# Query tiles of the last head group of a top-k attention in falling order of size

**Trace summary.** One profiled execution on the slowest core, in us unless ns is written; L12 is line 12 of the kernel. 1 busy time (PEld: TensorE's weight loads), 2 busy tenths in 40 slices (PEclk: granted clock), 3 DMA queues, 4 the chain that ended last, 5 costly groups with the idle time before them and its releaser, 6 DMA issues. The chain is left out here.

```text
span 846.7 us, 18016 instructions
## 1 busy us (share of the span) xinstructions
PE 681.6 (81%) x5942; PEld 373.0 (44%) x5942; DVE 642.9 (76%) x1906; ACT 482.7 (57%) x1020; POOL 446.3 (53%) x800
## 2 busy tenths in 40 slices
PE   5973896588887997997898898898798798846992
PEld 4752473243443443443444444444344344632671
DVE  4378131797999999999999999999999992784231
ACT  4346133377765776676676676676676677253231
POOL 4406575075888876555455455455555541016663
PEclk9985899689999999999999999999999999976996
DMA  8900511466000521400300310210120003301514
GB/s 244 339 2 32 146 49 35 139 196 109 2 2 2 122 90 57 81 1 2 73 10 2 67 16 1 60 23 2 45 38 2 2 2 101 101 7 46 146 41 121
DMA packets 48755, 54.06 MB, mean 64 GB/s; under 512 B 4997, under 2 KB 37813, under 8 KB 48405
## 3 DMA queue, kind: packets, MB, share of 16 engines
q1 hardware_dynamic: 45268, 46.37, 21.3%
q0 software_dynamic: 3392, 6.51, 2.4%
HBM read 27.52 MB, written 19.84 MB: 56 GB/s over the span
## 5 line engine op out<-in xcount | busy, mean ns | idle before, releaser
L1797 DVE MAX8 top<-W1s 128x8 f32<-128x1024 f32 (+7 forms) x256 | 194.4, 759 | 8.9
L1094 ACT ACTIVATE W2s<-PS 128x512 f32<-128x512 f32 x288 | 168.9, 595 | 49.6 <-PE PS L1156 46.8
L1799 DVE MATCH_REPLACE8 W1s<-top,W1s 128x1024 f32<-128x1024 f32 (+7 forms) x256 | 190.1, 742 | 0.0
L1156 PE MATMUL PS<-arena 128*128 128x256 bf16 (+7 forms) x896 | 180.8, 282 | 1.9 <-DMA arena<-in_L_attn_a_W_k_dram 1.9
L1812 DVE CUSTOM_DVE_ANT_0 larger<-PS,GAIN 128x512 bf16<-128x512 f32 (+7 forms) x256 | 108.6, 448 | 23.2 <-PE PS L1156 12.5
L1156 PE MATMUL PS<-W2s,VA 128*9 128x128 f32 x2304 | 110.7, 275 | 12.2 <-ACT W2s L1094 11.2
L1102 ACT ACTIVATE GAIN<-PS 128x512 f32<-128x512 f32 (+4 forms) x176 | 91.4, 519 | 37.5 <-DVE mx L1812 23.8
L1156 PE MATMUL PS<-ident_b,BIAS 128*128 128x512 bf16 x288 | 110.7, 384 | 2.3 <-ACT W2s L1094 2.0
L1156 PEld LDWEIGHTS PS<-arena 128*128 128x128 bf16 (+1 forms) x896 | 85.4, 109 | 47.2 <-issue 3.0
L698 POOL DMA_INDIRECT BACK<-arena x74 | 70.4, 951 | 39.7 <-issue 21.7
L817 POOL CAST mh<-mx 128x4 bf16<-128x4 f32 x64 | 12.9, 201 | 132.4 <-DVE mx L1812 132.1
(11 more groups left out here) (205 smaller groups left out, 1188.8 us busy)
## 6 DMA issues: line engine op xcount, KB each, us to landing
arena<-stacks SPq DMA_DIRECT2D x32, 192.0 KB
W1s<-in_L_ffn_W_dram SPq DMA_DIRECT2D x2, 2048.0 KB, 8.9
big<-big SPq DMA_DIRECT2D x32, 128.0 KB, 2.4
stacks<-arena SPq DMA_DIRECT2D x8, 384.0 KB, 2.9
XS<-arena SPq DMA_DIRECT2D x2, 1290.0 KB, 13.7
XNI<-BACK SPq DMA_DIRECT2D x8, 256.0 KB, 3.9
stacks<-arena SPq DMA_DIRECT2D x8, 256.0 KB, 3.3
arena<-XS SPq DMA_DIRECT2D x14, 129.0 KB, 2.8
```

The costliest lines, as they stand in the source:

```text
L1094: act.activation(PROB[n % 4], PS[:, 4 + n % 2, :], ACT.Exp, scale=HD ** -0.5).then_inc(prob_ready, 1)
L1156: return pe.matmul(out_, lhsT, rhs, start=start, stop=stop, skip_group_check=True)
L1797: dve.max(top8[:, :], kv).then_inc(top_step, 1)
L1799: dve.match_replace(kv, top8[:, :], kv, TAKEN).then_inc(top_step, 1)
```

**Timings so far.**

- median of 3 runs: 854.29 us (849.95 to 855.67)
- profiled execution: its time, its span: 849.51 us, 846.7 us
- busy TensorE matmul, VectorE, ScalarE, GpSimd: 681.6, 642.9, 482.7, 446.3 us
- VectorE `top` (L1797 and L1799): 194.4 + 190.1 us
- VectorE `row_max` (L1812): 108.6 us
- granted clock of TensorE, whole execution: 0.938

**Task.**

```python
match_gate = sigmoid(einsum('bqhd,bkhd->bhqk', q_I, k_I) + gate_bias)
importance = repeat(w * match_gate, hpi, axis=1)        # 4 indexer heads, 4 heads under each
...
_, top_idx = top_k(imp_sel, k_limit)                    # keep k_t of them, causal
...
scores = einsum('bhqd,bhkd->bhqk', q, k) / sqrt(hd) + bias
attn = softmax(scores, axis=-1)
o = einsum('bhqk,bhkd->bhqd', attn, v)
```

**Change tried.** The last head group takes its eight query tiles as 7, 6, 5, 4, 3, 2, 1, 0 and no longer as 7, 5, 3, 1, 6, 4, 2, 0. The other seven groups keep their order. The instructions are the same in number and shape; their order, and the bank plan worked out from it, differ.

```diff
 ORDER = [7, 5, 3, 1, 6, 4, 2, 0]
-ORDER_LAST = [7, 5, 3, 1, 6, 4, 2, 0]
+ORDER_LAST = [7, 6, 5, 4, 3, 2, 1, 0]
 
 UNITS = [(n, qt) for n in range(PAIRS) for qt in (ORDER if n < PAIRS - 1 else ORDER_LAST)]
```

**Effect.** Change in run time: +0.47%.

| | before | falling order |
|---|---|---|
| median of 20 runs each | 851.28 us (848.47 to 855.67) | 855.13 us (851.86 to 858.03) |
| ratio, 95% interval | | 1.0047 (1.0034 to 1.006) |
| profiled execution: its time, its span | 849.51 us, 846.7 us | 857.19 us, 855.4 us |

What follows compares the result with a forecast made beforehand. The end of the units was taken as TensorE's start of slot 60, held back by VectorE, plus its work from there. +5 - 0.4 - 0.6 = +4 us on 854.3 gave about 858 us, range 852 to 862.5.

Steps and rivals of the forecast that it cites:

- The main cause: Before slot 60: VectorE must first do tops of units 57 to 59, 18 blocks for 12, delaying TensorE's start there.
- The size of the shift: Start of slot 60: six more blocks cost VectorE 6.4 us; TensorE starts some 5 us later than 671 us.
- The step down to 5 us: Ahead of slot 60: TensorE may run one or two us ahead of VectorE, so 6.4 us becomes some 5.
- from slot 60 on TensorE alone sets the time: From slot 60 to the end of the units: the end is TensorE's start there plus its work from there.
- the shorter emptying: After slot 63: 10 key blocks instead of 16, at 1.1 us each; the six blocks move into slots 60 to 63.
- The rival: Slots 60 to 63 absorb the moved blocks; only the emptying counts, 6.6 us, giving 847.7 us; no separate chance given.
- -0.4 us for the row maxima: TensorE from slot 60 on: 21 blocks of row maxima where there were 22, saving perhaps 0.4 us.
- -0.6 us for less idle time: TensorE after its later start of slot 60: a little less idle time, entered in the sum as -0.6 us.

**Why the prediction was right.**

The prediction was 858 us, 852 to 862.5, from a base of 854.3, that is +4 us; 855.13 us was measured, on a base of 851.28 us. Point by point:

- The main cause. The falling order puts larger tiles into units 57 to 59 (tiles 6, 5, 4 for 5, 3, 1: 18 key blocks for 12), and VectorE, which sets the pace there, must take their top 32 keys before the pipeline comes to slot 60. TensorE meets the large units' scores and values only from slot 60 on, and from there it is full. So its start, not the length of the emptying, moves the end. With the passes of these three units narrowed to the old 12 blocks, and the falling order kept, the stretch from the output of unit 46 to that of unit 63 fell from 121.81 to 115.07 us, under the 117.68 us of the kernel before, and the kernel took 850.05 us where the kernel before took 850.47 beside it.
- The size of the shift. The forecast was that VectorE comes 6.4 us later to slot 60 and that TensorE starts some 5 us later; measured 6.14 and 4.72 us. The 6.4 us were worked out from single passes, 0.13 us a block and pass. The step down to 5 us was an estimate, that TensorE may run one or two us ahead of VectorE; it measured 6.14 - 4.72 = 1.42 us. That TensorE waits there for what VectorE frees was right as well: 6.1 of its 6.8 us of idle time between 650 and 680 us ended with an instruction of VectorE, 3.6 of them with row maxima.
- The forecast that from slot 60 on TensorE alone sets the time held in the falling order: with six more blocks of tops in units 61 to 63, the same stretch took 121.81 us, unchanged, with VectorE busy 9.62 of 10 us between 700 and 710 us.
- The forecast that the shorter emptying does not pay held: after the output of unit 59 the last four units took 12.68 us where they had taken 17.79, which is 5.11 us less and not 6 x 1.1 = 6.6, and the whole was longer nevertheless. The rival, that the six blocks saved would count in full (847.7 us), failed, and in an order half way, 7, 6, 4, 2, 5, 3, 1, 0 (three blocks fewer in the emptying), the stretch was 119.05 us and not 114.4.
- Mis-sized: the terms for what comes after the start of slot 60, -0.4 us for the row maxima and -0.6 us for less idle time, -1.0 us together. They measured -0.59 us, as the sum of a gain that was about twice the forecast and a loss that was not foreseen. The rows are TensorE's work from the output of unit 55 to that of unit 63: before, in the falling order, and in the falling order with TensorE's waits ahead of it filled by idle matmuls. Columns as in the earlier trace rows: length, busy time of the five engines, granted clock, DMA share, GB/s.

```profile
672.60:718.83 46.23, 44.27 (x522) 22.68 (x520) 31.16 (x113) 34.31 (x75) 14.87 (x39) 1.00 0.15 47
679.78:725.42 45.64, 43.91 (x522) 23.48 (x520) 26.68 (x115) 33.77 (x74) 13.48 (x39) 0.97 0.14 48
678.41:722.70 44.29, 42.55 (x522) 23.03 (x520) 26.57 (x115) 33.69 (x75) 13.76 (x39) 1.00 0.15 50
```

The loss is the clock. TensorE's granted clock fell to half in three places, the last at the start of slot 60. There it cost 1.35 us: 45.64 for 44.29 us, with TensorE busy 1.36 us longer over the same matmuls. At the full clock the work from slot 60 on was 46.23 - 44.29 = 1.94 us shorter than before. The row maxima are 0.4 us of that, as forecast: 16 matmuls of 448 columns, 0.19 us apart, became 16 of 384 columns, 0.16 us apart. The logits, which the forecast left out, are 0.1 us: one group of four matmuls took 0.49 us where it had taken 0.59. The rest, about 1.4 us by subtraction and 0.6 in the forecast, is TensorE waiting less. Only 0.2 us of it shows as idle time (1.96 us before, 1.74 with the waits filled); the others would be pauses too short to show beside matmuls whose recorded times overlap. The forecast had read TensorE of the old order as full from 671 us by the stretch from 680 to 690 us, 9.75 of 10 us; between 690 and 700 us it was busy 9.37 and VectorE 9.79.

The sum is then +4.72 - 1.94 + 1.35 = +4.13 us, against a forecast of +5 - 1.0 = +4. Two errors of about a microsecond met and cancelled, so that the sum came out this close is luck; the way and the main term are not.

The Trainium skill, on the page Perfetto Trace Analysis, section Optimization Strategy, says that a kernel can have several regimes with another busiest engine in each, and that one may gain by interleaving them. This trace agrees from the other side: the old order interleaved VectorE's large tops with TensorE's large units, with VectorE at 9.62 and TensorE at 9.75 of 10 us between 680 and 690 us; the falling order separates them (VectorE 9.80 and TensorE 7.27 of 10 us between 670 and 680 us, then VectorE 7.30 and TensorE 10.00 between 690 and 700), and the stretch is 4.13 us longer.

**What to carry to other kernels.**

Where units of unequal size run through a pipeline in which one engine does a unit early and another does it late, order the last ones so that both engines stay full until the end; sorting them by size shortens the emptying, but it lets the early engine hold back the late one while the large units are still ahead of it. To judge such an order, find the moment from which the late engine is hardly ever idle and ask what sets it; what stands behind that moment on other engines was free here, up to the six blocks of tops that were tried. None of the orders tried was better than the old one. And mark both ends of the changed stretch by the same instruction in both traces: here two executions with the same work on TensorE both took 121.81 us over it, where whole executions of one kernel scatter by 6 to 7 us.

**What the runs showed of the hardware.**

TensorE's clock fell in a stretch in which TensorE was merely short of work. In the falling order the granted clock was 0.51 (1.2 instead of 2.4 GHz for nearly all of it) from 655 to 662 us, after a wait of 2.48 us that ended at 653.57 us, and low again near 670 and 680 us:

```profile
655.00:662.00 7.00, 7.00 (x54) 2.41 (x51) 6.79 (x19) 3.32 (x8) 3.02 (x8) 0.51 0.01 4
668.00:672.00 4.00, 4.00 (x36) 1.42 (x33) 3.86 (x9) 1.64 (x4) 2.04 (x6) 0.59 0.01 2
679.00:683.00 4.00, 3.97 (x22) 1.96 (x23) 3.59 (x11) 1.68 (x4) 3.22 (x7) 0.58 0.01 4
```

TensorE is "busy" for 14.97 of these 15 us because its matmuls take longer: a matmul of 128x384 took 0.53 us at 680.41 us and 0.33 us at 682.80 us.

The length of a wait does not tell whether the clock will fall. The kernel before had a wait of 2.84 us at the same place, ended at 650.85 us, and its clock stayed at 1.00. Nor do the instructions around the wait. One head group earlier all kernels do the same work, with a wait of 2.84 us on TensorE (2.83 in the third), and these are 5 us around its end in four executions: before, in the falling order, with the waits of the last group filled, and with the narrowed tops.

```profile
584.70:589.70 5.00, 3.70 (x56) 1.97 (x56) 4.90 (x11) 2.85 (x7) 2.54 (x3) 1.00 0.02 3
587.16:592.16 5.00, 3.70 (x56) 1.97 (x56) 4.90 (x11) 2.85 (x7) 2.55 (x3) 1.00 0.01 3
586.00:591.00 5.00, 3.70 (x42) 1.94 (x44) 4.90 (x10) 1.94 (x5) 2.54 (x3) 0.66 0.01 3
592.21:597.21 5.00, 3.69 (x40) 1.87 (x40) 4.90 (x11) 1.76 (x5) 2.55 (x3) 0.66 0.02 3
```

TensorE is busy 3.70 or 3.69 us in all four, and the clock is 1.00 in two and 0.66 in two. So how often the falling order pays the 1.35 us at slot 60 is not shown. Both profiled executions with its work on TensorE unchanged did: its own, and the one with wider tops in units 61 to 63, which took 45.65 us behind slot 59. Over the 20 executions of the falling order the mean clock of the whole kernel and the time go together: the five at 0.927 took 857.19 to 858.03 us, the two at 0.938 took 851.86 and 852.34 us.

The Trainium skill, on the page TensorE: Matmul & The Clock Gate, section HAM oscillation — how this bites in real kernels, describes a kernel whose waits between bursts slow the clock again, so that every burst starts slow. This case agrees in part: the clock fell near TensorE's waits, here shorter than in that kernel, but after the same wait of 2.84 us it fell in some executions and stayed at 1.00 in others. And most of the slow time cost nothing, since VectorE was behind there anyway: of the three places only the last did, 1.35 us.
